# Spectral-mixing chunks: the modes' loads move from SP's queue to Pool's, and two small changes at the start of the inverse transform

## The chip, the cores and the metric

One core of one Trainium2 chip runs the whole program in one launch. The metric is the device time of that launch in microseconds (us), as the median of the runs shown. Everything is float32.

## The reference, cut to what matters

The input is x, 8 images of 64 channels of 256 x 256 pixels. Layer 0 (a shift convolution with attention) gives a new x, and layer 1 adds a spectral convolution to it:

```python
x = x + _L0_conv_ref(_gn(x), ...)
x = x + _L1_conv_ref(_gn(x), w1_real, w1_imag, w2_real, w2_imag)

# _L1_conv_ref: 32 x 32 low modes, at the top and at the bottom of the row axis
x_ft = jnp.fft.rfft2(x)
top = jnp.einsum('bixy,ioxy->boxy', x_ft[:, :, :m1, :m2], w1)
bot = jnp.einsum('bixy,ioxy->boxy', x_ft[:, :, -m1:, :m2], w2)
...
return jnp.fft.irfft2(out_ft, s=(h, w))
```

Layer 0's result is kept in an internal DRAM tensor (`x_scratch` in the trace). The change touches layer 1 alone.

## The kernel before, in words

Layer 1 is one block of five instruction streams: SP (which only issues DMAs), Pool, TensorE, ScalarE (ACT) and VectorE (DVE). They meet in semaphores. It has three stages.

**Forward transform.** SP loads layer 0's result in 64 tiles of 2 MB (8 channels of one image, two DMAs each). TensorE turns rows and columns into the 64 x 32 modes of each image, ACT stores them to a DRAM tensor (`modes_in`). The last image's modes are stored in two steps: rows 0 to 7 first (semaphore `first_stored`), the rest afterwards (`modes_stored`).

**Mixing.** For each of 2048 modes, TensorE multiplies the modes of all images by a 64 x 64 complex weight matrix. The modes are cut into 8 chunks of 256 (`2 * NCH` chunks). A chunk needs 2 MB of modes (`XM[j]`) and 8 MB of weights (`WT[j]`), in one of two buffers j. Before the change the modes come through SP's queue (the loop at L876 to L894) and the weights through Pool's (`weights`, L1400 to L1413: one DMA for the real part and one for the imaginary part). Chunk ch's loads are asked for when chunk ch - 2 has been multiplied (`mixed`), as its buffer is then free. The weights of chunk 0 and half of those of chunk 1 are asked for at once when the forward stage's buffers are free; the other half of chunk 1 and its modes wait for the last image's modes to be stored, since that store reads memory they overwrite. TensorE works a chunk in two halves (`mixed` counts halves, 16 in all); ACT and DVE evict each half, and ACT stores it to a DRAM tensor (`modes_out`). The two tables of the inverse transform (`irow`, `icol`) are loaded by SP behind the modes of chunk 4.

**Inverse transform.** The work is 64 tiles (8 images in reverse order, 8 groups of 8 channels), in 8 buffers `XW`. Tile 0 stayed in SBUF since the forward stage (`KEPT = 1`). SP loads tiles 1 to 4 when chunk 6 is mixed (L917 to L919) and from tile 5 on when chunk 7 is mixed (L925 to L932). Tile t of 8 or more waits until tile t - 8 has been stored (`stored`). Each image also needs its own mixed modes: the first image's come through a short way (`YF`), the others by `y_load`, in the same queue of SP. `y_load(1)`, for the second image, first waits until all mixed modes have been stored (`y_stored`) and stands behind tile 5. For each pair of channels (four pairs a tile), TensorE makes rows and columns, DVE adds the result to the tile in place (L1373, `added`), and Pool stores a tile when its four pairs are added (L1417 to L1420, two DMAs of 1 MB). DVE touches the second image's modes first in `mean(1)` (L1350), behind the eighth pair.

SP's and ACT's DMAs go through hardware queues (q1 and q10 in the profile), Pool's through a software queue (q0).

Of the kernel before, what the change touches and what calls it, by code (L numbers as in the profile page):

```python
# [27 lines left out]
P = 128  # L28
B, C, H, W = 8, 64, 256, 256
M1, M2 = 32, 32  # L30
# [18 lines left out]
KX = 2 * M1  # L49
CG = 8  # L50
NG = C // CG
# [64 lines left out]
def program(nc, x, w1m, b1m, w2m, b2m, sa1, sa2, gamma, beta, wr1, wi1, wr2, wi2, const, out):  # L116
    top = ExitStack()
    with top:
        def sem(name):
            return top.enter_context(nc.semaphore(name))  # L120
# [10 lines left out]
        out_rows = out.rearrange("b c h w -> h (b c) w")  # L131
# [26 lines left out]
        with ph:  # L158
            NX = 4
# [20 lines left out]
            T = table(ph, names)  # L180
# [562 lines left out]
        with ph:  # L743
# [35 lines left out]
            NRF = C // 2  # L779
# [17 lines left out]
            WT = [wide[:, i * C * MC:(i + 1) * C * MC].rearrange("p (o m) -> p o m", o=C) for i in range(2)]  # L797
            XM = [mid[:, (1 - i) * 2 * B * MC:(2 - i) * 2 * B * MC].rearrange("p (b m) -> p b m", m=MC) for i in range(2)]
            YS = [low[:, i * M2 * C:(i + 1) * M2 * C] for i in range(2)]
            w_loaded = [sem(f"mode_loaded{i}") for i in range(2)]  # L800
            p_loaded = [sem(f"mode_weights{i}") for i in range(2)]
            y_stored = [sem(f"mode_stored{i}") for i in range(2)]
            mixed, out_act, out_dve = sem("mode_mixed"), sem("mode_out_act"), sem("mode_out_dve")
# [35 lines left out]
            with nc.Block() as block:  # L839
# [20 lines left out]
                @block.sync  # L860
                def _(sp):
                    for n in ("frow", "fcol", "both", "ident"):
                        sp.dma_start(*TF[n]).then_inc(f_tab, 16)
                    for t in range(B * NG):
                        c, g = t // NG, t % NG * CG
                        if t >= NXF:

                            sp.wait_ge(sums_done, 2 * (t - NXF + 1))
                            sp.wait_ge(diff_done, 2 * (t - NXF + 1))
                            sp.wait_ge(sq_done, 4 * (t - NXF + 1))  # L870
                        for a in (1, 0):
                            sp.dma_start(XWF[t % NXF][:, a, :, :].rearrange("p c w -> p (c w)"),
                                         x1_rows[a * P:(a + 1) * P, c // 2, c % 2, g * W:(g + CG) * W]
                                         ).then_inc(f_loaded[t % NXF], 16)

                    for ch in range(2 * NCH):  # L876
                        s, cw, j = ch // NCH, ch % NCH, ch % 2
                        if ch == 0:

                            sp.wait_ge(modes_stored, (B - 1) * 48)  # L880
                            sp.wait_ge(first_stored, 48)
                            sp.wait_ge(f_row_done, B * NRF)
                            sp.wait_ge(tr_done, B * NRF)
                        if ch == 1:

                            sp.wait_ge(modes_stored, B * 48)
                        if ch >= 2:

                            sp.wait_ge(mixed, 2 * (ch - 1))
                        pos = cw * MC if s == 0 else KX * M2 - MC - cw * MC  # L890
                        sp.dma_start(XM[j][:, :, :], xm[:, :, pos:pos + MC]).then_inc(w_loaded[j], 16)
                        if ch == NCH:
                            for n in ("irow", "icol"):
                                sp.dma_start(*T[n]).then_inc(tab, 16)  # L894

                    def x_load(t):

                        c, c0 = B - 1 - t // NG, group_at(t % NG)
                        for a in (1, 0):
                            sp.dma_start(XW[t % NX][:, a, :, :].rearrange("p c w -> p (c w)"),  # L900
                                         x1_rows[a * P:(a + 1) * P, c // 2, c % 2, c0 * W:(c0 + CG) * W]
                                         ).then_inc(loaded[t % NX], 16)

                    def y_load(i):

                        if i >= 2:
                            sp.wait_ge(same_done, PIECES * (i - 1))
                            sp.wait_ge(cross_done, 4 * (i - 1))
                        if i == 1:
                            for j in range(2):  # L910
                                sp.wait_ge(y_stored[j], 2 * NCH * 64)
                            sp.wait_ge(y_first, 10 * 16)
                        c = B - 1 - i
                        sp.dma_start(YA[i % 2][:, :, :], yd[2 * c:2 * c + 2, :, :, :].rearrange("q k m c -> (q k) m c")
                                     ).then_inc(y_loaded[i % 2], 16)

                    sp.wait_ge(mixed, NRO - 2)  # L917
                    for t in range(KEPT, IN_W0):
                        x_load(t)  # L919

                    for j in range(2):
                        sp.wait_ge(y_stored[j], (2 * NCH - 1) * 64)
                    for q in range(2):
                        sp.dma_start(YF[q * C:q * C + 56, :, :], yd[2 * B - 2 + q, 0:56, :, :]).then_inc(y_first, 16)
                    sp.wait_ge(mixed, NRO)  # L925
                    for t in range(IN_W0, B * NG):
                        if t >= NX:

                            sp.wait_ge(stored[t % NX], t // NX * 32)
                        x_load(t)  # L930
                        if t == IN_W0 or t % NG == 3 and 0 < t // NG < B - 1:
                            y_load(t // NG + 1)  # L932

                @block.tensor
                def _(pe):
# [93 lines left out]
                    for r in range(NRO):  # L1029
                        s, h, j = r // (2 * NCH), r % 2, r // 2 % 2  # L1030
                        if h == 0:
                            pe.wait_ge(w_loaded[j], (r // 4 + 1) * 16)
                            pe.wait_ge(p_loaded[j], (r // 4 + 1) * 32 + 32 * j)
                        if r == 1:
                            pe.wait_ge(tr_out, B * NRF)
                            pe.wait_ge(var_done, B)
# [345 lines left out]
                def _(pool):  # L1382
# [17 lines left out]
                    def weights(ch, o0, o1):  # L1400
                        s, cw, j = ch // NCH, ch % NCH, ch % 2
                        for part in range(2):
                            pool.dma_start(WT[j][part:P:2, o0:o1, :], views[s][part][:, o0:o1, cw * MC:(cw + 1) * MC]
                                           ).then_inc(p_loaded[j], 16)

                    weights(0, 0, C)
                    weights(1, 0, C // 2)
                    pool.wait_ge(modes_stored, B * 48)
                    weights(1, C // 2, C)
                    for ch in range(2, 2 * NCH):  # L1410

                        pool.wait_ge(mixed, 2 * (ch - 1))
                        weights(ch, 0, C)  # L1413
                    for t in range(B * NG):
                        c, c0 = B - 1 - t // NG, group_at(t % NG)

                        pool.wait_ge(added, 4 * (t + 1))  # L1417
                        for a in range(2):
                            pool.dma_start(out_rows[a * P:(a + 1) * P, c * C + c0:c * C + c0 + CG, :],  # L1419
                                           XW[t % NX][:, a, :, :]).then_inc(stored[t % NX], 16)  # L1420
                    for q in range(NX):
                        pool.wait_ge(stored[q], B * NG // NX * 32)


# [23 lines left out]
```

## Time and profile before

| what | value |
|---|---|
| median of 3 runs | 2757.01 us (2754.14 to 2757.51) |
| profiled execution, device time | 2753.78 us |
| its span, first to last instruction | 2751.8 us |
| TensorE busy, share of the span | 78% |
| DVE, ACT, Pool busy | 74%, 51%, 35% |
| DMA, moved in all | 957.95 MB, mean 348 GB/s |

A page of the profile shows one execution. Its busy shares are means over stages with different limits, so the stage at hand is read from views of its own: a table of windows (busy time of each engine, granted TensorE clock, DMA share and GB/s in a stretch), the chain of work that ended last, the timeline of an engine or queue, and the DMA view (packets, bytes and share of each queue). In the DMA share, 1.00 to 1.05 is what the 16 DMA engines show when they are full, as packets overlap a little.

### The profile page before, as it was taken

The numbers are of one execution on the slowest core, as the hardware profiler recorded it, in microseconds if no ns is written. First come the engines' busy times: TensorE is split into PE (matmuls) and PEld (weight loads), VectorE is DVE, ScalarE is ACT, GpSimd is POOL, SyncE is SP. The second block draws the span as 40 slices with busy tenths as digits, with TensorE's granted clock in tenths as the row PEclk, the third lists the DMA queues.
The fourth block names the chain that finished last, engine by engine and source line by source line (L and its number), as shares of the span: only waits on it lengthen the run. The fifth ranks groups of instructions, "written<-read, shape, count | busy, mean of one in ns | idle before, by whom it ended". The sixth has DMA issues, their size and how long they took to land.

```text
span 2751.8 us, 34775 instructions
## 1 busy us (share of the span) xinstructions
PE 2146.9 (78%) x12978; PEld 1066.4 (39%) x12978; DVE 2031.2 (74%) x2280; ACT 1397.8 (51%) x1754; POOL 966.4 (35%) x557
## 2 busy tenths in 40 slices
PE   0000089999999999996999999956777999888894
PEld 0000033333333333332555555546775555444452
DVE  8999989999999999997988888840003665555452
ACT  1111178988889888985777777720001221221110
POOL 1000033566466456545765666621000222111121
PEclk9999999999999999998999999988898999999997
DMA  9999779999999999988777777779998999999999
GB/s 400 431 431 421 323 225 337 344 344 354 339 340 353 331 344 345 348 292 322 264 275 275 274 266 271 261 255 333 393 394 331 404 417 417 417 418 417 417 417 384
DMA packets 420187, 957.95 MB, mean 348 GB/s; under 512 B 13996, under 2 KB 326108, under 8 KB 375932
## 3 DMA queue, kind: packets, MB, share of 16 engines
q1 hardware_dynamic: 230332, 594.31, 57.5%
q0 software_dynamic: 52208, 201.95, 18.4%
q10 hardware_dynamic: 137488, 159.53, 17.3%
q8 instruction: 104, 1.70, 0.2%
q14 instruction: 55, 0.45, 0.0%
HBM read 662.00 MB, written 293.60 MB: 347 GB/s over the span
## 4 chain that ended last, share of the span: by engine, by line
PE 29%; DMA 15%; DVE 5%; issue 2%; another core or an unknown queue 0%; ACT 0%; SPq 0%; POOL 0%; ACTq 0%; DVEq 0%
DMA out<-arena 8%; PE psum L1075 8%; PE psum L956 8%; PE psum L1049 5%; PE psum L1004 4%; DMA arena<-modes_in 4%; PE psum L970 3%; DVE arena L1226 3%; DMA arena<-modes_out 2%; PE psum L1065 2%; DVE arena L1246 1%; DMA arena<-x_scratch 1%; DVE arena L1373 0%; DVE arena L1285 0%
## 5 line engine op out<-in xcount | busy, mean ns | idle before, releaser
L472 PE MATMUL psum<-mix_u,wcur 128*64 128x512 f32 x2048 | 880.0, 592 | 1.6 <-DVE mix_u L566 1.5
L472 PE MATMUL psum<-mix_v,wcur 128*64 128x512 f32 x2048 | 880.0, 592 | 0.0
L1075 PE MATMUL psum<-tab_irow_icol,inv_t 128*128 128x512 f32 x1024 | 492.1, 604 | 49.5 <-ACT inv_t L1197 45.6
L472 PEld LDWEIGHTS psum<-mix_u,wcur 128*64 128x64 f32 x2048 | 278.1, 136 | 589.4 <-issue 581.3
L1373 DVE TENSOR_TENSOR arena<-arena,psum 128x1024 f32<-128x1024 f32 x256 | 312.3, 1220 | 229.6 <-PE psum L1075 220.9
L1389 POOL TENSOR_TENSOR arena<-arena 128x1024 f32<-128x1024 f32 x128 | 350.2, 2744 | 227.3 <-PE psum L956 183.0
L384 POOL COPY mix_v<-mix_u 64x2321 f32<-64x2321 f32 x128 | 380.3, 2971 | 27.6 <-PE psum L472 19.7
L723 DVE SCALAR_TENSOR_TENSOR tiles<-psum,pcur,tiles 128x2048 f32<-128x2048 f32 x128 | 300.5, 2348 | 45.7 <-PE psum L472 45.3
L511 ACT ACTIVATE tiles<-tiles,pcur 128x2048 f32<-128x2048 f32 x128 | 268.1, 2095 | 104.3 <-DVE tiles L730 99.3
L288 DVE BATCH_NORM_STATS2 stats<-tiles 128x6 f32<-128x512 f32 x512 | 305.3, 676 | 13.2 <-DMA tiles<-x 13.0
L730 DVE SCALAR_TENSOR_TENSOR tiles<-tiles 128x2048 f32<-128x2048 f32 x128 | 311.5, 2434 | 4.0
L1419 POOL DMA_DIRECT2D out<-arena x128 | 115.3, 905 | 564.8 <-DVE arena L1373 564.8
L1197 ACT ACTIVATE inv_t<-psum 128x256 f32<-128x256 f32 x256 | 97.2, 383 | 422.0 <-PE psum L1065 422.0
L956 PE MATMUL psum<-arena,tab_frow_fcol_both_ident 128*64 128x512 f32 x1024 | 261.7, 632 | 31.4 <-DVE arena L1226 31.4
L1096 ACT ACTIVATE arena<-arena 128x1024 f32<-128x1024 f32 x256 | 269.8, 1054 | 26.6 <-DMA arena<-x_scratch 24.2
L472 PEld LDWEIGHTS psum<-mix_v,wcur 128*64 128x64 f32 x2048 | 278.2, 136 | 0.0
L486 ACT ACTIVATE mix_v<-mix_u 64x2322 f32<-64x2322 f32 x128 | 273.8, 2139 | 3.1
L1075 PEld LDWEIGHTS psum<-tab_irow_icol,inv_t 128*128 128x128 f32 x1024 | 197.5, 194 | 193.1 <-issue 131.2
L1226 DVE TENSOR_TENSOR arena<-arena 128x1024 f32<-128x1024 f32 x128 | 254.8, 1992 | 1.7 <-DMA arena<-x_scratch 1.3
L499 ACT ACTIVATE tiles<-mix_u,pcur 128x2048 f32<-128x2048 f32 x128 | 254.5, 1988 | 0.1
L1049 PE MATMUL psum<-arena 128*16 128x64 f32 x4096 | 169.6, 356 | 90.7 <-issue 55.6
L396 PE MATMUL psum<-raw,s_ones_dmask_spread_npix 128*128 128x24 f32 x4 | 1.0, 386 | 297.9 <-PEq L211 297.9
(186 smaller groups left out, 2065.1 us busy)
## 6 DMA issues: line engine op xcount, KB each, us to landing
arena<-x_scratch SPq DMA_DIRECT2D x254, 1024.0 KB, 8.9
mix_u<-x SPq DMA_DIRECT2D x120, 1280.0 KB, 9.3
tiles<-x SPq DMA_DIRECT2D x64, 2048.0 KB, 12.4
x_scratch<-tiles ACTq DMA_DIRECT2D x128, 1024.0 KB, 9.1
out<-arena POOLq DMA_DIRECT2D x128, 1024.0 KB, 41.8
arena<-L_conv_w_real POOLq DMA_DIRECT2D x7, 4096.0 KB, 22.2
arena<-L_conv_w_imag POOLq DMA_DIRECT2D x7, 4096.0 KB, 31.0
arena<-modes_in SPq DMA_DIRECT2D x8, 2048.0 KB, 32.9
```

Of the source, the lines that this page charges most:

```text
L288: last = nc.vector.bn_stats(stats[:, at:at + 6], XT[t % NX][:, q * 512:(q + 1) * 512])
L384: nc.gpsimd.tensor_copy(V[n % NV][C:P, 0:k], U[n % NU][C:P, SHIFT:SHIFT + k]).then_inc(up_done, 1)
L472: last = nc.tensor.matmul(bank(k * 4 + q, 512, C, e * C), wcur[j][:, e, m * C:(m + 1) * C], taps[e][:, r0:r0 + 2, m:m + W], start=(m == 0) ...
L486: nc.scalar.activation(V[n % NV][0:C, 0:k], U[n % NU][C:P, 0:k], ACT.Copy).then_inc(low_done, 1)
L723: nc.vector.scalar_tensor_tensor(out=G[n % 4][:, :], in0=psum[:, k * SC:(k + 1) * SC], scalar=pcur[j][:, 3:4], in1=G[n % 4][:, :], op0=ALU ...
L730: nc.vector.scalar_tensor_tensor(out=G[n % 4][:, :], in0=G[n % 4][:, :], scalar=1.0, in1=XC[n % 4][:, :], op0=ALU.add, op1=ALU.mult, accum ...
L956: last = nc.tensor.matmul(bank(n % 4, 512, C, par * C), frow[:, par, :], ED[n // 2 % NE][par][:, n % 2 * 2:n % 2 * 2 + 2, :], start=True, ...
L1049: last = nc.tensor.matmul(psum[32 * k:32 * k + 2 * B, at:at + C], XM[j][:, :, kx * M2 + ky], WT[j][:, :, kw * M2 + ky], start=True, stop=True)
L1075: last = nc.tensor.matmul(bank(n % 2 * 2 + a), TS[n % 2][:, a * P:(a + 1) * P], icol, start=True, stop=True)
L1226: v.tensor_tensor(ED[h % NE][0][:, :, :], XWF[t % NXF][:, 0, half, :], XWF[t % NXF][:, 1, half, :], ALU.add).then_inc(sums_done, 1)
L1373: nc.vector.tensor_tensor(xw, xw, psum[:, n % 2 * 1024:n % 2 * 1024 + 1024] .rearrange("p (a k) -> p a k", a=2), ALU.add).then_inc(added, 1)
L1389: nc.gpsimd.tensor_tensor(ED[h % NE][1][:, :, :], XWF[t % NXF][:, 0, half, :], XWF[t % NXF][:, 1, half, :], ALU.subtract).then_inc(diff_do ...
```

## The change

Five edits.

1. The modes' loads of the 8 chunks leave SP's queue for Pool's. In Pool's queue each chunk's modes now stand ahead of its weights, and count on the weights' semaphore `p_loaded`; `w_loaded` goes away. Chunk 0's modes stand between chunk 0's weights and the first half of chunk 1's; Pool therefore waits for `first_stored` ahead of that half.
2. The tables `irow` and `icol` are asked for right behind the forward stage's tiles.
3. In the inverse stage `y_load(1)` stands behind tile 7 (`NX - 1`) and no longer behind tile 5, so the loads of tiles 6 and 7 no longer wait for `y_stored`.
4. Tile 0 is stored by pairs of channels: eight DMAs of 256 KB, two behind each of its four additions, in place of two of 1 MB behind the fourth.
5. The counts on `stored[0]` are raised to match (by 96).

```diff
-            w_loaded = [sem(f"mode_loaded{i}") for i in range(2)]
...
-                    for ch in range(2 * NCH):
-                        s, cw, j = ch // NCH, ch % NCH, ch % 2
-                        if ch == 0:
-
-                            sp.wait_ge(modes_stored, (B - 1) * 48)
-                            sp.wait_ge(first_stored, 48)
-                            sp.wait_ge(f_row_done, B * NRF)
-                            sp.wait_ge(tr_done, B * NRF)
-                        if ch == 1:
-
-                            sp.wait_ge(modes_stored, B * 48)
-                        if ch >= 2:
-
-                            sp.wait_ge(mixed, 2 * (ch - 1))
-                        pos = cw * MC if s == 0 else KX * M2 - MC - cw * MC
-                        sp.dma_start(XM[j][:, :, :], xm[:, :, pos:pos + MC]).then_inc(w_loaded[j], 16)
-                        if ch == NCH:
-                            for n in ("irow", "icol"):
-                                sp.dma_start(*T[n]).then_inc(tab, 16)
+                    for n in ("irow", "icol"):
+                        sp.dma_start(*T[n]).then_inc(tab, 16)
...
-                            sp.wait_ge(stored[t % NX], t // NX * 32)
+                            sp.wait_ge(stored[t % NX], t // NX * 32 + (96 if t % NX == 0 else 0))
                         x_load(t)
-                        if t == IN_W0 or t % NG == 3 and 0 < t // NG < B - 1:
+                        if t == NX - 1 or t % NG == 3 and 0 < t // NG < B - 1:
                             y_load(t // NG + 1)
...
-                            pe.wait_ge(w_loaded[j], (r // 4 + 1) * 16)
-                            pe.wait_ge(p_loaded[j], (r // 4 + 1) * 32 + 32 * j)
+                            pe.wait_ge(p_loaded[j], (r // 4 + 1) * 48 + 32 * j)
...
+                    def modes(ch):
+                        s, cw, j = ch // NCH, ch % NCH, ch % 2
+                        pos = cw * MC if s == 0 else KX * M2 - MC - cw * MC
+                        pool.dma_start(XM[j][:, :, :], xm[:, :, pos:pos + MC]).then_inc(p_loaded[j], 16)
+
                     weights(0, 0, C)
+                    pool.wait_ge(modes_stored, (B - 1) * 48)
+                    pool.wait_ge(first_stored, 48)
+                    modes(0)
                     weights(1, 0, C // 2)
                     pool.wait_ge(modes_stored, B * 48)
+                    modes(1)
                     weights(1, C // 2, C)
                     for ch in range(2, 2 * NCH):
 
                         pool.wait_ge(mixed, 2 * (ch - 1))
+                        modes(ch)
                         weights(ch, 0, C)
                     for t in range(B * NG):
                         c, c0 = B - 1 - t // NG, group_at(t % NG)
 
+                        if t == 0:
+                            for k in range(0, CG, 2):
+
+                                pool.wait_ge(added, k // 2 + 1)
+                                for a in range(2):
+                                    pool.dma_start(out_rows[a * P:(a + 1) * P, c * C + c0 + k:c * C + c0 + k + 2, :],
+                                                   XW[0][:, a, k:k + 2, :]).then_inc(stored[0], 16)
+                            continue
```

## Rows read from the trace of the kernel before

**Rows 1.** Windows: stretch, us, busy PE PEld DVE ACT POOL, PEclk, DMA share, GB/s

```profile
1890.00:2060.00 170.00, 121.22 (x2916) 114.91 (x2907) 14.87 (x11) 13.04 (x11) 18.84 (x12) 0.89 1.02 394
2130.00:2720.00 590.00, 540.62 (x1476) 283.99 (x1477) 329.97 (x281) 120.07 (x274) 110.61 (x123) 0.96 1.02 415
```

**Rows 2.** Windows of 10 us, same columns, where the DMA engines are not full

```profile
1790.00:1800.00 10.00, 10.00 (x59) 5.33 (x60) 9.76 (x19) 8.14 (x15) 6.43 (x3) 1.00 0.00 0
...
1820.00:1830.00 10.00, 10.00 (x92) 10.00 (x91) 2.12 (x6) 3.27 (x8) 1.22 (x2) 1.00 1.02 387
...
1870.00:1880.00 10.00, 10.00 (x256) 9.66 (x248) 1.40 (x1) 1.33 (x1) 0.00 (x0) 0.99 0.80 274
1880.00:1890.00 10.00, 10.00 (x261) 9.86 (x254) 1.65 (x1) 1.55 (x1) 1.92 (x1) 1.00 0.39 72
...
2090.00:2100.00 10.00, 1.97 (x50) 1.66 (x41) 1.22 (x1) 1.02 (x1) 0.00 (x0) 0.78 0.95 320
2100.00:2110.00 10.00, 3.60 (x7) 2.07 (x8) 4.35 (x5) 5.00 (x6) 0.00 (x0) 0.50 0.68 270
2110.00:2120.00 10.00, 10.00 (x26) 5.27 (x25) 4.88 (x4) 1.53 (x4) 0.00 (x0) 0.87 0.73 306
2120.00:2130.00 10.00, 9.89 (x29) 4.98 (x27) 5.44 (x6) 2.42 (x6) 2.92 (x4) 1.00 0.63 226
```

**Rows 3.** Chain that ended last, in mixing: start us, us, what

```profile
1831.06 35.43 DMA arena<-modes_in
1866.73 37.93 PE psum L1049 x759
...
2033.71 34.10 DMA arena<-modes_in
```

**Rows 4.** DMA view of the span: issues, KB each, median us to landing

```profile
arena<-modes_in SPq DMA_DIRECT2D x8, 2048.0 KB, 32.9
...
modes_out<-arena ACTq DMA_DIRECT2D x64, 128.0 KB, 5.8
```

**Rows 5.** DMA view, 1850 to 1866: queue, packets, MB, share of 16 engines

```profile
q0 software_dynamic: 1295, 5.14, 80.6%
q1 hardware_dynamic: 1297, 1.31, 23.1%
```

**Rows 6.** DMA view, 1888 to 1894, same columns

```profile
q0 software_dynamic: 3, 0.01, 0.7%
```

**Rows 7.** Timeline of mixing: start us, us, instruction [idle before <-releaser]

```profile
1815.71 1.71 POOL L1403 DMA_DIRECT2D arena<-L_conv_w_real  x1 [11.27 <-PE psum L970]
...
1847.63 1.10 POOL L1403 DMA_DIRECT2D arena<-L_conv_w_real  x1 [26.41 <-DMA modes_in<-arena]
...
1888.08 1.94 POOL L1403 DMA_DIRECT2D arena<-L_conv_w_real  x1 [37.97 <-PE psum L1049]
...
1923.71 1.79 POOL L1403 DMA_DIRECT2D arena<-L_conv_w_imag  x1 [12.29 <-issue]
...
2065.10 4.46 SPq L900 DMA_DIRECT2D arena<-x_scratch  x8
```

**Rows 8.** Timeline where mixing ends and the inverse begins, same columns

```profile
2092.00 1.68 SPq L900 DMA_DIRECT2D arena<-x_scratch  x2
...
2103.19 0.32 SPq L914 DMA_DIRECT2D arena<-modes_out  x1
...
2111.89 1.22 DVE L1373 TENSOR_TENSOR arena<-arena,psum 128x1024 f32<-128x1024 f32 x1 [5.65 <-PE psum L1075]
...
2120.29 1.78 POOL L1419 DMA_DIRECT2D out<-arena  x2 [76.04 <-DVE arena L1373]
...
2128.40 0.80 SPq L900 DMA_DIRECT2D arena<-x_scratch  x2
2128.49 0.21 DVE L1350 TENSOR_TENSOR arena<-arena,mrow 1x64 f32<-1x64 f32 x1
```

**Rows 9.** Stores of tile 0 (L1419, 2120 to 2122)

```profile
DMA to landing us min/median/max: 5.5/6.4/7.2
```

More of the change, by code:

```diff
@@ L1421, in _ @@
                     for q in range(NX):
-                        pool.wait_ge(stored[q], B * NG // NX * 32)
+                        pool.wait_ge(stored[q], B * NG // NX * 32 + (96 if q == 0 else 0))
 _INS = ["x", "L0_conv_mlp1_w", "L0_conv_mlp1_b", "L0_conv_mlp2_w", "L0_conv_mlp2_b", "L0_conv_sa1_w",
```

## The prediction, as it was put on record before the changed kernel ran

> **What bounds the kernel now.** I read the windows first. From 2130 to 2720 the DMA share is 1.02 at 415 GB/s, and in the steady part of mixing 1.02 at 394 GB/s, while TensorE is busy 541 of 590 us and 121 of 170 us [rows 1]. So the DMA engines bound both stages, and layer 1 ends when its bytes are through. What can be won is DMA time in which nothing moved. The finer windows show two such holes [rows 2]: 1870 to 1890 (274 and 72 GB/s) and 2090 to 2130 (320, 270, 306, 226 GB/s). The chain of waits then tells why the first is there. TensorE waited 35.43 us, from 1831.06 to 1866, for chunk 0's modes, though their weights had been on the way since 1815.71 [rows 3, 7]. The DMA view of that stretch gives the cause: SP's queue and Pool's got the same number of packets, 1297 and 1295, but 1.31 MB against 5.14 MB, as the modes' packets hold 1 KB and the weights' 4 KB [rows 5]. The modes get a fifth of the bytes, so 2 MB of modes and the weights behind them, chunk 1's among them, land nearly together (median 32.9 us for the modes, [rows 4]). Both buffers are then full, and the DMA stands until chunk 0 is mixed and chunk 2 is asked for at 1888.08 [rows 7].
>
> **Edit 1, start of mixing.** In Pool's single queue, chunk 0's weights come first (8.39 MB, the KB of the code in MB), then its modes (2.10 MB), and only then chunk 1. Pool's wait for `first_stored` now holds back the first half of chunk 1's weights until about 1831 (when SP passed the same wait, [rows 3]). That costs nothing: chunk 0's 8.39 MB at 387 GB/s [rows 2] take 21.7 us from about 1818 (2.3 us behind the issue of [rows 7]; an estimate), to 1840. Uncovered it would be a hole from the end of those weights on. The wait for the rest of the store, behind which chunk 1's modes and second half now stand, ends near 1848 as before [rows 7]; the first half, 4.19 MB or 10.8 us, lies in front of it, behind the modes.
> Chunk 0 is in when its 10.49 MB and the last image's store (2.1 MB) are through: 12.6 / 0.387 = 32.5 us, 1850.5 instead of 1866.7. It takes 21.3 us to mix (1866.73 to the request at 1888.08, [rows 3, 7]), so chunk 2 is asked for at 1872. Chunk 1 is in after 23.1 MB, about 1877. The queue is not empty at 1872, and the hole closes. Its worth: in 1870 to 1890 3.46 MB moved [rows 2], at 394 GB/s [rows 1] it would have been 7.88; 4.42 / 0.394 = **11.2 us**. Bounds: nothing, if chunk 0 is no earlier, and 14 if the slow stretches on either side go too.
>
> **Edit 1, the six later turnovers.** A chunk needs 10.49 MB of loads and 1.05 MB of stores (eight of [rows 4]'s 128 KB), 29.3 us at 394 GB/s; mixing takes 21.3 to 24 us (chunk 7: landed at 2067.8, mixed at 2092.0, [rows 3, 8]). So chunk ch is asked for 5 to 8 us before chunk ch - 1 has landed. Against this stands how long Pool's queue takes to begin: the weights issued at 1888.08 had moved 3 packets by 1894 [rows 6, 7], nearly 6 us. Before, SP's modes filled those 6 us; now nothing does once the queue runs dry. Lead and delay are about equal, so I take zero. The bounds are 9 us lost, if each of six turnovers stands for 1.5 us, and as much won, if mixing's 394 GB/s came up to the inverse's 415 (5% of 176 us, [rows 1]). Issue costs Pool at most 1.9 us a DMA [rows 7], eight times, and Pool has nothing else to do in mixing.
>
> **Edit 2.** The tables are 384 KB, 1.0 us at 394 GB/s. They move out of mixing to where the DMA carries nothing (1790 to 1800, 0 GB/s, [rows 2]): **1.0 us** won. Nothing stands behind them in SP's queue until chunk 6 is mixed.
>
> **The end of mixing.** Because every chunk now has 5 to 8 us of lead, tiles 1 to 4 (8.4 MB, asked for with chunk 6 mixed; at 2065.10 before, [rows 7]) start while more of chunk 7's weights are open, where the lead was 2.7 us (2065.10 to 2067.8). They share the engines, chunk 7 lands some us later than alone, and the tiles are in before mixing ends. I take **2 us lost** (0 to 5).
>
> **Edits 3 and 4, start of the inverse stage.** Count from M, the end of mixing (2092.0 before). Before, 1122 of the 1660 a full 40 us would have carried at 415 GB/s (sums of the four rows of ten us, in units of 10 KB) moved from 2090 to 2130 [rows 2]: 5.4 MB short, 13 us. After: the loads of tiles 5 to 7 (6.3 MB), `y_load(1)` (1.05) and the last small stores (0.65) follow each other without the wait that held tiles 6 and 7 until 2103.19 [rows 8], 8.0 MB or 19.3 us. The first pair is added at M + 21.1 (2111.89 + 1.22) instead of the tile stored at M + 28.3 (2120.29), so tile 0's 2.1 MB leave, and tile 8's load (before at M + 36.4, 2128.40) follows at about M + 32. By M + 36.5, when tile 1's store is due (behind its eighth addition, as `mean(1)` at 2128.49 is, [rows 8]), 12.2 MB or 29.4 us of work is done; 7.1 us stay open. 13 - 7.1 = **5.9 us**; I take 5.5, between 0 (the pairs bring no earlier load) and 8. Of this edit 3 alone earns little: without it tiles 6 and 7 would be in by M + 26, also ahead of need. Edit 3 also puts `y_load(1)` behind 4.2 MB more, 10 us later, to about M + 22; DVE needs it at M + 36.5, so it costs nothing; uncovered, DVE's later additions and all stores would wait for it. Pool's eight issues take 0.9 us each as the two of tile 0 do (1.78 us for two, [rows 8]), inside the 2.15 us of a pair.
> The two 1 MB stores of tile 0, issued 0.9 us apart, landed 5.5 and 7.2 us after their own issue [rows 9], the second 2.6 us behind the first: the fixed part of the one overlaps the other. The Trainium skill, "DMA: Bandwidth & Descriptors", section "Bandwidth", speaks against edit 4: it asks for DMAs of 1 MiB or more, and its fit (2.0 us plus bytes / 436 GB/s) makes a 256 KB store 2.6 us. By that, eight in series would end at about M + 42, later than before. The row shows an overlap, so I keep my sum and make of the series a rival.
>
> **Sum.** 11.2 + 0 + 1.0 - 2 + 5.5 = 15.7 us. From 2130 on the DMA is full and its bytes are the same, so what is saved ahead of it arrives at the end. The profiled execution's 2753.8 us becomes 2738.1. It lies 3.2 us under the median of 2757.0, so the median becomes **2741.3 us**.
>
> **Rivals.**
> - *Turnovers stand open.* Each chunk waits for Pool's slow start: lead 5 to 8 us against nearly 6 [rows 6]. At 1.5 us in six turnovers 9 us go, 2750. For: that one start. Against: it fell on an empty queue; here the queue still holds the previous weights.
> - *Which queue carries the modes makes no difference.* Mixing keeps its length, as chunk 0 lands no earlier (its modes late behind `first_stored`, or their share of the engines as small as before), and only the start of the inverse is won: 2757.0 - 5.5 = 2751.5. Against: 1.31 MB in 16 us is the share of a second queue [rows 5], and there is none now. The Trainium skill, "DMA: Bandwidth & Descriptors", section "Issuing engines are not separate DMA queues", would have it so: DMAs of all queues run on the same 16 engines, and the choice saves only issue time.
> - *Slower: Pool's queue takes no more.* At 1923.71 Pool issued the imaginary weights of chunk 3 only after 12.29 us in which it waited for nothing that the profile shows, until chunk 2's had landed [rows 7]: with 8 MB open, 4 more were not taken. If 2 MB of modes fill that room too, a chunk's loads start only when the previous chunk has landed, and each of seven turnovers stands for nearly 6 us [rows 6]: 2741.3 + 41 = 2782. It decides if less than 10 MB may be open (4 of the previous chunk, 2 of modes, 4 of real weights). Against: at the start 12 MB were taken at once (the row at 1815.71 begins four issues without a wait).
> - *The second image's modes come late* behind tiles 6 and 7: the margin is 14 us; if it fails, the inverse starts with a stall of its size, about 2748.
> - *Slow pairs.* A store of 1 MB landed after 5.5 us [rows 9], of which 2.5 are its bytes at 415 GB/s, so some 3 us are fixed (an estimate). If eight stores of 256 KB ran in series at 3.6 us each, tile 0 would be gone at M + 50 instead of M + 36.4, and its 5.5 us won become about 5 us lost: 2752. Against: the overlap in that row.
> - *More than I count:* if tiles 1 to 4 don't delay chunk 7 and mixing's rate rises, 2 and some 6 of the 9 us more, 2733.
>
> **How the numbers follow.** Forecast 0.58, with its own range of 2734 to 2748; turnovers 0.13; no difference 0.11; slow pairs 0.03; slower 0.06; late modes 0.04; more 0.05. About 0.2%, 5.5 us, is what a measurement of this kernel can tell from no change: faster means below 2751.5. Faster: 0.58 + 0.05 + 0.04 + 0.09 of the turnovers + 0.04 of no difference = 0.80; same 0.04 + 0.07 + 0.03 less 0.01 = 0.13; slower 0.06 and that 0.01, for what I don't see, 0.07. The range of 2731 to 2755 leaves out the slower rival and the ends of the others.
>
> **What would show it.** In the profile after: TensorE starts chunk 0 near 1850; no window below 380 GB/s between 1870 and 1890; chunks every 28 to 29.5 us, so mixing ends between 2072 and 2082; the first store of tile 0 some 21 us behind that, tile 8's load at about M + 32; and 415 GB/s from there to the end. Wrong would be: windows below 350 GB/s at each turnover, or chunk 0 still at 1866, or DVE waiting at L1350 for the second image.

## The result, and the profile after

The changed kernel takes 2750.43 us (median of 15 runs) against 2757.72 us before: ratio 0.9972 (0.9965 to 0.9979), that is 7.7 us less. Forecast were 15.7 us less (2741.3), so the direction was right and the size twice too large; the time lies inside the stated 2731 to 2755, but outside the forecast's own 2734 to 2748. The profiled execution took 2748.08 us; its span is 2746.3 us, 5.5 under that of before. (Below, a gain in us is 1 less the ratio, times 2757.7.)

First the windows, as in [rows 2]: stretch, us, busy PE, PEld, DVE, ACT, POOL, PEclk, DMA share, GB/s.

```profile
1870.00:1880.00 10.00, 5.78 (x140) 5.06 (x131) 1.23 (x1) 1.02 (x1) 1.15 (x1) 0.96 1.02 391
1880.00:1890.00 10.00, 8.19 (x204) 8.18 (x208) 0.00 (x0) 0.00 (x0) 3.56 (x2) 0.70 1.01 391
...
2060.00:2070.00 10.00, 3.07 (x76) 3.05 (x80) 0.00 (x0) 0.00 (x0) 0.00 (x0) 0.50 1.01 426
2070.00:2080.00 10.00, 9.96 (x250) 9.63 (x245) 1.60 (x1) 1.37 (x1) 0.00 (x0) 0.99 1.00 406
2080.00:2090.00 10.00, 8.35 (x204) 7.67 (x194) 0.00 (x0) 0.00 (x0) 0.00 (x0) 1.00 0.64 119
2090.00:2100.00 10.00, 0.00 (x0) 0.00 (x0) 1.25 (x2) 1.02 (x1) 0.00 (x0) 0.71 0.90 344
2100.00:2110.00 10.00, 5.45 (x12) 3.16 (x13) 5.31 (x6) 5.38 (x7) 0.00 (x0) 0.61 1.01 425
2110.00:2120.00 10.00, 10.00 (x30) 5.32 (x29) 5.36 (x6) 1.54 (x4) 5.69 (x8) 1.00 0.58 235
2120.00:2130.00 10.00, 9.75 (x28) 4.89 (x27) 6.94 (x7) 3.77 (x7) 1.76 (x2) 1.00 0.83 316
2130.00:2140.00 10.00, 10.00 (x30) 5.44 (x29) 6.39 (x7) 3.50 (x6) 2.12 (x2) 1.00 0.85 279
```

The hole of 1870 to 1890 is closed: 391 GB/s twice, where [rows 2] had 274 and 72. But a new one stands at 2080 to 2090, 119 GB/s, where the DMA was full before; and 2130 to 2140 is at 279. TensorE's timeline (start us, us, instruction, idle before and who ended it) shows where the new hole comes from:

```profile
1854.02 12.12 PE L1030 MATMUL psum<-arena 128*16 128x64 f32 x295 [20.27 <-DMA arena<-modes_in]
...
2031.45 17.11 PE L1030 MATMUL psum<-arena 128*16 128x64 f32 x417 [8.98 <-DMA arena<-L_conv_w_imag]
...
2066.93 17.31 PE L1030 MATMUL psum<-arena 128*16 128x64 f32 x416 [13.27 <-DMA arena<-L_conv_w_imag]
2085.89 4.11 PE L1030 MATMUL psum<-arena 128*16 128x64 f32 x96 [1.64 <-issue]
```

Chunk 0 starts at 1854.0, 36.2 us behind the first weights (issued at 1817.81 in this execution), not 51 as in [rows 3, 7]. Up to chunk 6 (2031.45) the lead is kept. Chunk 7, however, starts 35.5 us behind chunk 6, and TensorE waits 13.27 us for its weights. The DMA queues say who had the engines meanwhile. SP's timeline, with the loads of tiles 1 to 4 at 2053.69, tiles 5 to 7 at 2090.06 and tile 8 at 2120.77:

```profile
2053.69 4.00 SPq L882 DMA_DIRECT2D arena<-x_scratch  x8
...
2090.06 3.19 SPq L882 DMA_DIRECT2D arena<-x_scratch  x6
...
2120.77 34.88 SPq L882 DMA_DIRECT2D arena<-x_scratch  x8
```

And the DMA views of 2054 to 2056, 2058 to 2066 and 2064 to 2066 (queue, packets, MB, share of 16 engines):

```profile
q0 software_dynamic: 190, 0.78, 99.5%
...
q1 hardware_dynamic: 363, 2.67, 79.3%
q10 hardware_dynamic: 128, 0.52, 15.9%
q0 software_dynamic: 58, 0.20, 6.2%
...
q1 hardware_dynamic: 115, 0.84, 98.9%
q0 software_dynamic: 4, 0.02, 2.0%
```

Until 2056 Pool's queue, with chunk 7's weights, has the engines alone. From 2058 on, with the tiles in SP's queue, only 58 packets of weights pass in 8 us, 0.20 MB: they trickle, while SP's queue gets 363 packets and 2.67 MB. Near the end 4 weight packets go in 2 us, with 2.0% of the 16 engines' time, a third of one engine. A weight packet by itself took 0.17 us (190 in two us at 99.5% of the engines), so the last ones came at a third of an engine's pace. That is what one engine would show that is behind the others and gives its packets in turn to the weights and to the tiles, whose packets take 0.28 us in the mean (363 in 8 us at 79.3%); the views don't tell the engines apart, so this is a reading. The tiles, the first of which DVE adds to at 2117.69, go ahead on all the others, and TensorE stands still for the rest of chunk 7's weights. Mixing ends at 2090.06, 272.2 us behind the first weights, against 276.3 before. The tiles are in soon after 2080, and with nothing else to load the DMA stands until mixing ends: the hole has moved.

Pool's timeline of the first turnover answers to [rows 6] and the row at 1923.71 of [rows 7]:

```profile
1876.93 1.15 POOL L1390 DMA_DIRECT2D arena<-modes_in  x1 [19.26 <-PE psum L1030]
1882.13 1.79 POOL L1384 DMA_DIRECT2D arena<-L_conv_w_real  x1 [4.05 <-issue]
1883.92 1.77 POOL L1384 DMA_DIRECT2D arena<-L_conv_w_imag  x1
```

The modes are taken at once, but the real weights only 4.05 us later, at the moment when the previous chunk has landed (TensorE starts it at 1881.81); the other five turnovers have 3.8 to 7.8 us there. The modes' 2 MB fill most of that time: from 1870 to 2030 no window of 10 us is below 372 GB/s, and the lowest, 2030 to 2040 behind the wait of 7.8 us, moved 354.

### The profile page after: what moved, and what is told of

It reads as the page before. It is cut to its first block, busy times and chain, and to the rows that moved or that the text cites. A ratio compares the mean times of both kernels' runs of the same rounds, so it can differ in the third digit from the quotient of the medians.

```text
span 2746.3 us, 34772 instructions
## 1 busy us (share of the span) xinstructions
PE 2147.0 (78%) x12978; PEld 1067.2 (39%) x12978; DVE 2030.7 (74%) x2280; ACT 1398.1 (51%) x1754; POOL 981.4 (36%) x571
## 4 chain that ended last, share of the span: by engine, by line
PE 28%; DMA 16%; DVE 6%; issue 2%; POOL 1%; SPq 0%; ACT 0%; ACTq 0%; DVEq 0%
DMA out<-arena 8%; PE psum L1056 8%; PE psum L938 7%; PE psum L986 4%; DMA arena<-L_conv_w_imag 4%; PE psum L952 3%; PE psum L1030 3%; DVE arena L1207 3%; DMA arena<-modes_out 2%; PE psum L1046 2%; DVE arena L1227 1%; DMA arena<-x_scratch 1%; DMA modes_in<-arena 0%; DVE arena L1266 0%; DVE arena L1354 0%
## 5 line engine op out<-in xcount | busy, mean ns | idle before, releaser
L384 POOL COPY mix_v<-mix_u 64x2321 f32<-64x2321 f32 x128 | 375.9, 2937 | 29.9 <-PE psum L472 22.0
## 6 DMA issues: line engine op xcount, KB each, us to landing
tiles<-x SPq DMA_DIRECT2D x64, 2048.0 KB, 12.4
```

The costliest lines, as they stand in the source:

```text
L384: nc.gpsimd.tensor_copy(V[n % NV][C:P, 0:k], U[n % NU][C:P, SHIFT:SHIFT + k]).then_inc(up_done, 1)
```

## The experiments

The theory (*the hole moved*): edit 1 closes the hole at chunk 0, but a chunk's lead of 5 us or more lets tiles 1 to 4 push chunk 7's weights aside, and the time comes back as a hole behind the tiles. Its rivals: Pool's queue loses it at the turnovers; the inverse stage's edits cost it; or mixing never gained it. All were timed against the kernel before on the same chip; W is the issue of the first weights and M the end of mixing. M - W and 7 - 6, the time from TensorE's start of chunk 6 to its start of chunk 7, are from the one profiled execution of each kernel, whose own time stands in the last column; 7 - 6 is given where all modes are in Pool's queue.

| kernel | median us | ratio (95%) | M - W | 7 - 6 | profiled us |
|---|---|---|---|---|---|
| changed kernel | 2750.43 | 0.9972 (0.9965 to 0.9979) | 272.2 | 35.5 | 2748.08 |
| edits 1 and 2 alone | 2752.91 | 0.9982 (0.9974 to 0.9991) | 269.4 | 33.7 | 2746.43 |
| edits 3 to 5 alone | 2757.52 | 1.0002 (0.9993 to 1.0010) | 277.6 | | 2756.72 |
| changed, tile 0 stored whole | 2753.57 | 0.9987 (0.9977 to 0.9997) | 264.1 | 30.2 | 2742.21 |
| changed, tiles wait for chunk 7 | 2745.32 | 0.9957 (0.9944 to 0.9969) | 262.0 | 30.2 | 2742.65 |
| changed, tiles in Pool's queue | 2746.23 | 0.9956 (0.9943 to 0.9969) | 271.9 | 30.3 | 2746.23 |
| before, tiles wait for chunk 7 | 2760.36 | 1.0004 (0.9996 to 1.0013) | 276.1 | | 2760.32 |
| edits 1 and 2, tiles wait | 2749.33 | 0.9968 (0.9955 to 0.9981) | 265.3 | 28.9 | 2749.89 |
| changed, wait, two tiles by pairs | 2744.23 | 0.9950 (0.9937 to 0.9963) | 263.3 | 29.2 | 2743.70 |
| changed, wait, modes split | 2744.17 | 0.9950 (0.9936 to 0.9964) | 263.0 | | 2742.46 |
| changed, wait behind tile 1 | 2748.21 | 0.9966 (0.9955 to 0.9976) | 268.2 | 34.6 | 2748.36 |
| all that helped | 2742.29 | 0.9942 (0.9928 to 0.9956) | 261.9 | | 2742.29 |

### The two halves of the change, each alone

Edits 1 and 2 alone: the diff ahead of the prediction without its changes to `y_load`, to Pool's stores and to `stored`.

> Edits 1 and 2 alone; the inverse stage as before. Theory (the hole moved): the hole of 1870 to 1890 closes, but tiles 1 to 4 then take the DMA engines while chunk 7's weights are still open, so chunk 7 lands late and a hole opens behind those tiles. From the first weight issue to the end of mixing 272 us (276.3 before, 272.3 in the changed kernel); time 2 to 4 us under the kernel before. Rival (mixing brings its full 11 us, and the inverse stage's edits gave it back): 10 to 12 us under the kernel before.

Measured 5.0 us won (2.5 to 7.2): above the theory's 2 to 4 by the midpoint, and far from the rival's 10 to 12. M - W is 269.4; the hole stands at the end here too (172 GB/s in the ten us ahead of M).

Edits 3 to 5 alone, on the kernel before:

> Edits 3 to 5 alone, on the mixing of before. Theory (the hole moved): tile 8's load comes 5.5 us earlier relative to the end of mixing, but the DMA is short again around tile 1's store, so 3 us are won, between 2 and 5. Rival (mixing brings its full 11 us and these edits cost): 3 us or more slower than the kernel before.

Measured nothing: 0.6 us slower, between 1.9 won and 2.8 lost. Neither expectation held. Tile 8's load did come earlier, at M + 31.9 and not M + 36.4, but the windows show what became of it. The kernel before, three windows from its M + 20 on and the 90 us behind its M:

```profile
2112.00:2122.00 10.00, 10.00 (x29) 5.32 (x28) 5.80 (x5) 1.92 (x5) 1.71 (x2) 0.97 0.54 228
2122.00:2132.00 10.00, 9.75 (x28) 4.89 (x27) 6.25 (x7) 3.38 (x6) 1.83 (x3) 1.00 0.79 282
2132.00:2142.00 10.00, 10.00 (x30) 5.44 (x29) 7.13 (x6) 3.89 (x7) 2.12 (x2) 1.00 1.01 370
...
2092.00:2182.00 90.00, 75.35 (x203) 39.98 (x204) 49.23 (x44) 22.09 (x43) 13.76 (x16) 0.91 0.89 347
```

And the kernel with edits 3 to 5 alone:

```profile
2117.06:2127.06 10.00, 10.00 (x29) 5.32 (x29) 6.11 (x5) 1.92 (x5) 5.71 (x8) 1.00 0.52 209
2127.06:2137.06 10.00, 9.75 (x28) 4.97 (x27) 6.18 (x7) 3.38 (x6) 1.77 (x2) 1.00 0.78 303
2137.06:2147.06 10.00, 10.00 (x30) 5.22 (x29) 7.00 (x6) 3.89 (x7) 2.12 (x2) 1.00 0.86 302
...
2097.06:2187.06 90.00, 75.12 (x204) 39.73 (x205) 49.57 (x44) 22.42 (x44) 18.01 (x22) 0.91 0.91 355
```

The second ten us rise from 282 to 303, the third fall from 370 to 302: tile 8 is loaded earlier, and then the DMA is short until more tiles are stored. Over 90 us the mean goes from 347 to 355 GB/s, 1.7 us of 90 at 415.

The changed kernel with tile 0 stored whole (edit 4 undone):

```diff
-                        if t == 0:
-                            for k in range(0, CG, 2):
...
-                            continue
```

> The changed kernel with tile 0 stored whole (edit 4 undone; edits 1 to 3 stay). Theory (the pairs bring tile 8's load forward, but the DMA is short again ahead of tile 1's store): 2 to 4 us slower than the changed kernel, tile 8's load 5 to 6 us later. Rival (edit 3 is what shortens the start of the inverse, the pairs nothing): within 1 us of the changed kernel.

Measured 3.6 us under the kernel before, so 4.1 above the changed kernel, at the theory's upper end (tile 8's load at M + 35.7, 5 us later). Against edits 1 and 2 alone (5.0 won) edit 3 shows no gain. The intervals of these pairs overlap: that edit 4 brings something here is likely, not shown, and edit 3 brings nothing measurable.

The profile of this kernel is of the fastest of its twelve executions, 11.4 us under their median, and holds something else:

```profile
2028.39 12.00 PE L1030 MATMUL psum<-arena 128*16 128x64 f32 x289 [6.83 <-DMA arena<-L_conv_w_imag]
...
2058.54 17.40 PE L1030 MATMUL psum<-arena 128*16 128x64 f32 x416 [7.07 <-DMA arena<-L_conv_w_imag]
```

Its mixing is that of the changed kernel, and SP asked for the four tiles just as early (2051.53, with chunk 6 mixed). Yet chunk 7 starts 30.2 us behind chunk 6, TensorE waits 7.07 us and not 13.27, and the ten us ahead of M moved 349 GB/s where the changed kernel's profile has 118. From 2056 to 2060, 4.5 us behind SP's request, only 11 weight packets were left; in the changed kernel from 4.3 us behind it on there were 58. So the hole at the end comes in some executions and not in others: 35.5, 33.7 and 30.2 us in three profiles of the same mixing. The times agree with that. The three kernels of this mixing scatter with a standard deviation of 3.8 to 4.9 us, the kernel before with 2.0 to 2.7, and the kernels below in which all four tiles wait with 2.0 to 3.3. What leaves more or fewer packets for the end was not found.

### Keeping the tiles behind chunk 7

```diff
                     sp.wait_ge(mixed, NRO - 2)
+                    sp.wait_ge(p_loaded[1], NCH * 48 + 32)
                     for t in range(KEPT, IN_W0):
                         x_load(t)
```

> The changed kernel, and SP waits for chunk 7's modes and weights to land before it asks for tiles 1 to 4. Theory (the hole moved): chunk 7 lands some 28.5 us behind chunk 6 and not 35, mixing ends 265 to 267 us behind the first weight issue, no window between there and 30 us ahead of it is under 380 GB/s, and the time is 5 to 7 us under the changed kernel, 2743 to 2745. Rival (turnovers in Pool's queue, where the real weights are taken only when the previous chunk has landed, cost what was won): the six turnovers stay, mixing ends 270 us or later, and the time is within 2 us of the changed kernel.

Measured 2745.3 us, 11.9 us under the kernel before: the wait wins 4.1 us more than the change itself (5.1 by the medians; the two intervals overlap a little), though SP asks for the tiles later. That is at or under the lower end of the theory's 5 to 7. TensorE's timeline and the windows of this kernel:

```profile
2029.65 11.97 PE L1031 MATMUL psum<-arena 128*16 128x64 f32 x289 [5.50 <-DMA arena<-L_conv_w_imag]
...
2059.84 17.04 PE L1031 MATMUL psum<-arena 128*16 128x64 f32 x416 [7.36 <-DMA arena<-L_conv_w_imag]
```

```profile
2050.00:2060.00 10.00, 2.64 (x68) 2.31 (x62) 1.23 (x1) 1.02 (x1) 0.00 (x0) 0.75 0.89 327
2060.00:2070.00 10.00, 10.00 (x252) 9.76 (x253) 0.00 (x0) 0.00 (x0) 0.00 (x0) 0.91 0.92 359
2070.00:2080.00 10.00, 9.41 (x236) 8.86 (x232) 1.64 (x1) 1.53 (x1) 0.00 (x0) 1.00 1.01 411
2080.00:2090.00 10.00, 1.56 (x40) 1.17 (x32) 1.22 (x1) 1.02 (x1) 0.00 (x0) 0.79 1.02 296
```

Chunk 7 starts 30.2 us behind chunk 6 instead of 35.5, TensorE waits 7.36 us instead of 13.27, and the window of 119 GB/s is gone. What was not foreseen is the small price in its place: around 2060 the DMA is short (327 and 359 GB/s) while SP sees the landing and its first packets come. M - W fell to 262.0, by 10.2 us; 5.3 of these are the step from chunk 6 to chunk 7 in these two executions, the rest differs between executions as mixing's rate does (below).

The same on the kernel before, which has the modes in SP's queue:

```diff
                     sp.wait_ge(mixed, NRO - 2)
+                    sp.wait_ge(w_loaded[1], NCH * 16)
+                    sp.wait_ge(p_loaded[1], NCH * 32 + 32)
```

> The kernel before (modes in SP's queue, no other edit), with SP waiting for chunk 7's modes and weights before it asks for tiles 1 to 4. Theory (edit 1 closes the hole of 1870 to 1890, and the wait only keeps it closed at the end): the hole stays here, tiles 1 to 4 lose 4 us of start, chunk 7 lands 1 to 2 us earlier, and the time is within 3 us of the kernel before. Rival (the wait by itself is what the waiting kernel won, whichever queue carries the modes): 5 us or more under the kernel before.

Measured 1.1 us slower (1.1 won to 3.6 lost): the wait by itself brings nothing, as the theory had it. The hole at chunk 0 is there, as its windows show:

```profile
1880.00:1890.00 10.00, 10.00 (x257) 9.85 (x253) 1.37 (x1) 1.30 (x1) 0.00 (x0) 1.00 0.59 114
1890.00:1900.00 10.00, 10.00 (x257) 9.70 (x252) 1.66 (x1) 1.63 (x1) 3.69 (x2) 1.00 0.65 222
```

Edits 1 and 2 with the wait, without edits 3 to 5:

> Edits 1 and 2 with SP's wait for chunk 7, the inverse stage as before (edits 3 to 5 undone). Theory (mixing brings 11 us once its end is mended, the inverse stage's edits some 2): mixing ends 262 us behind the first weight issue and the time is 2747 to 2749, 2 to 4 us above the run with the wait and all edits. Rival (the inverse stage's edits bring the 5.5 us forecast when mixing is mended): 2751 or more.

Measured 2749.3 us, 8.8 under the kernel before (5.2 to 12.4), 3.9 better than the same without the wait. So edit 1 with its end mended brings 8.8, not 5.0, and edits 3 to 5 some 3 on top (2745.3), though these two intervals overlap. The time is 0.3 us above the theory's 2747 to 2749, the 3 us within its 2 to 4; the theory's 11 us for mixing lie within the interval of the 8.8.

A dose between: one tile of the four ahead of the wait.

```diff
                     for t in range(KEPT, IN_W0):
+                        if t == 2:
+                            sp.wait_ge(p_loaded[1], NCH * 48 + 32)
                         x_load(t)
```

> The changed kernel, with SP waiting for chunk 7's loads between tile 1 and tile 2: one tile of the four (2.1 MB) is asked for while chunk 7's weights are open. Theory (each tile asked for ahead of chunk 7's landing delays it by its own bytes at most, 5 us a tile): mixing ends 264 to 268 us behind the first weight issue, between 262 with none ahead and 272 with four, and the time lies at or up to 2 us above the run in which all four wait. Rival (that the tiles share the engines with chunk 7 isn't what makes it late, but the wait shifts something else): as the changed kernel, 2749 to 2752.

Measured 2748.2 us, between the two (2745.3 and 2750.4) but 2.9 above the waiting kernel, more than the 2 foreseen; its interval overlaps both of theirs. Its TensorE timeline:

```profile
2032.73 11.96 PE L1032 MATMUL psum<-arena 128*16 128x64 f32 x289 [6.17 <-DMA arena<-L_conv_w_imag]
...
2067.34 17.05 PE L1032 MATMUL psum<-arena 128*16 128x64 f32 x416 [11.85 <-DMA arena<-L_conv_w_imag]
```

Chunk 7 starts 34.6 us behind chunk 6 in this profile, 4.4 us later than in the waiting kernel's (a tile's own bytes at 415 GB/s are 5.1 us): one tile of 2.1 MB can be enough to make it late. What one tile costs against four can't be told from single profiles, as four tiles alone gave 30.2 to 35.5.

The other way to the same order: the loads of tiles 1 to 4 in Pool's queue behind chunk 7's weights, with semaphores of their own.

```diff
+                    pool.wait_ge(mixed, NRO - 2)
+                    for t in range(KEPT, IN_W0):
...
+                            pool.dma_start(XW[t % NX][:, a, :, :].rearrange("p c w -> p (c w)"),
...
+                                           ).then_inc(x_first[t], 16)
```

> The changed kernel, with the loads of tiles 1 to 4 in Pool's queue, behind chunk 7's weights, instead of SP's. Theory (the hole moved because two queues share by packets, and the tiles' packets of 8 KB take more than the weights' of 4 KB): in one queue chunk 7 lands first without SP's waiting, mixing ends 260 to 263 us behind the first weight issue, and the gap of SP's wait (278 GB/s in ten us of the run before) is not there: 1 to 3 us under that run, 2742 to 2744. Rival (chunk 7 is late for another reason, such as its weights being taken late by Pool's queue): mixing ends 268 us or later and the time is that of the changed kernel, 2748 to 2752.

Measured 2746.2 us, as good as the wait but not better; the 1 to 3 us hoped for did not come. M - W in its profile is 271.9, against the expected 260 to 263. The chain of waits has chunk 7's last load as

```profile
2036.26 28.17 DMA arena<-L_conv_w_imag
```

so chunk 7 landed at 2064.43, 29.9 us behind chunk 6 (whose landing let the real weights in at 2034.52): chunk 7 is not late in this order. The ten us lie earlier: chunk 6 was mixed 241.7 us behind W in this execution (2058.03 - 1816.32), 235.9 in the changed kernel's (2053.69 - 1817.81). From 1890 to 2050 the DMA moved 382 GB/s here, 391 in the changed kernel's profile and 397 in the waiting kernel's, with the same instructions in that stretch. M - W of one profile therefore carries some 5 us that are the execution's and not the kernel's, and 7 - 6 as much again where tiles are asked for early. What the order of the tiles is worth rests on the timed ratios: 4.1 us by the wait, 3.9 without edits 3 to 5, and 4.4 by Pool's queue.

### The turnovers, and what is left of the start

The waiting kernel with the modes of chunks 2 to 7 back in SP's queue:

```diff
+                    for ch in range(2, 2 * NCH):
...
+                        sp.dma_start(XM[j][:, :, :], xm[:, :, pos:pos + MC]).then_inc(w_loaded[j], 16)
...
                         pool.wait_ge(mixed, 2 * (ch - 1))
-                        modes(ch)
                         weights(ch, 0, C)
```

> The changed kernel with SP's wait for chunk 7, but only the modes of chunks 0 and 1 in Pool's queue; those of chunks 2 to 7 back in SP's. Theory (all that edit 1 brings lies at chunk 0; the six later turnovers cost the same in either queue): the time is within 2 us of the run with the wait and all modes in Pool's queue, 2744 to 2748, and the 160 us behind 1890 move 385 to 397 GB/s in either. Rival (Pool's queue, which takes the real weights only when the previous chunk has landed, stands at each turnover for some 0.6 us, and that is what is missing of the 12 us forecast): 3 to 4 us under the run with the wait, 2740 to 2742.

Measured 2744.2 us: inside the theory's 2744 to 2748, at its edge, and 1.9 us under the waiting kernel by ratio, which is less than the two intervals can tell from nothing. Its window of mixing's steady part:

```profile
1892.00:2050.00 158.00, 117.00 (x2815) 110.51 (x2809) 14.46 (x11) 12.98 (x11) 16.88 (x10) 0.92 1.03 398
```

398 GB/s is one above the expected 385 to 397 and one above the waiting kernel's 397. Within these intervals, all that edit 1 brings lies at chunks 0 and 1.

The waiting kernel with tile 1 stored by pairs too:

```diff
-                        if t == 0:
+                        if t <= 1:
...
-                                pool.wait_ge(added, k // 2 + 1)
+                                pool.wait_ge(added, 4 * t + k // 2 + 1)
```

> The changed kernel with SP's wait for chunk 7, and tile 1 stored by pairs as tile 0 is. Theory (what edit 4 moves forward leaves the DMA short again until tile 1's store): the windows from 30 to 60 us behind the end of mixing rise from 280, 318, 366 to 330 or more each, and the time is 2 to 3 us under the run with the wait, 2742 to 2743. Rival (small stores cost as much as they bring): within 1 us of the run with the wait, or above it.

Measured 2744.2 us, 1.9 us under the waiting kernel by ratio and 1.1 by median: between theory and rival. The windows from 30 to 60 us behind M are 311, 311 and 363 GB/s, not 330 each as the theory wanted. It stays open whether the second tile's pairs bring anything.

All that helped, together (the last two edits on the waiting kernel):

> What helped, together: modes of chunks 0 and 1 in Pool's queue and the others in SP's, SP's wait for chunk 7 ahead of tiles 1 to 4, tiles 0 and 1 stored by pairs, edits 2 and 3. Theory (the three gains lie in different places and add up: split modes some 2 us, tile 1's pairs some 2 us, each under the run with the wait alone): 15 to 17 us under the kernel before, ratio 0.9938 to 0.9946. Rival (both small gains were chance between runs): 12 us under, ratio 0.9955 or above.

Measured 2742.3 us, ratio 0.9942 (0.9928 to 0.9956), 16.0 us under the kernel before and 8.3 under the changed one. This is inside the theory's 15 to 17, and the best version; the rival's 12 (0.9955) lies at the edge of the interval, so the sum of the two small gains is likely, not certain.

## Why the prediction was wrong

**The start of mixing** held. Forecast was that the hole of 1870 to 1890 closes and is worth 11.2 us; the windows moved 391 GB/s there instead of 173 on average, 4.36 MB or 11.1 us at 394. Chunk 0 started 36.2 us behind the first weights, forecast 34.8. Part of the time saved there was handed back later.

**The end of mixing** is the step that failed: "2 us lost (0 to 5)". Of the 8.0 us between the forecast 15.7 and the measured 7.7, 5.2 are missing in edits 1 and 2: forecast 11.2 + 1.0 - 2 = 10.2 us, measured 5.0 (2.5 to 7.2). With the tiles behind chunk 7 the same edits bring 8.8 (5.2 to 12.4), so the early tiles cost some 4 us (3.9 and 4.1 by the two pairs with and without the wait, 4.4 by Pool's queue) on top of what the wait itself costs around 2060; the 3.4 us that are then still missing to 12.2 are within the interval. In the profile of the changed kernel the hole is larger: the ten us ahead of M moved 388 GB/s before and 118 after, 2.7 MB or 6.5 us at 415 GB/s; in the profile with tile 0 stored whole it is nearly absent. The kind of loss was foreseen (shared engines, chunk 7 later, tiles in before mixing ends), its size was not worked out. I had seen that tiles 1 to 4 would now meet more of chunk 7's weights. What I didn't do is apply my own reading of [rows 5], that the queues get as many packets as each other, to the last of these weights: by the reading above, an engine that still has some gives every second packet to a tile, with packets twice as large, and chunk 7 is in only with its last packet. The Trainium skill states the rule, in "DMA: Bandwidth & Descriptors", section "Queues, rings and completion order": an engine goes round the queues it has work for, one packet at a time. The 1297 packets against 1295 of [rows 5] agree with it, and so do the 4 weight packets of 2064 to 2066, at a third of one engine. By it the modes were the losers at chunk 0, and the last of the weights at chunk 7.

**Edits 3 and 4** are the second step that missed: forecast 5.5 us (0 to 8), measured nothing alone (1.9 won to 2.8 lost) and 2.8 to 3 on the changed or mended mixing, where the intervals of both pairs overlap. Tile 8's load came as early as forecast (M + 30.7; about M + 32 was forecast). But I counted the DMA as full from M + 36.5 on. It is not: the ten us from M + 40 on carried 235 to 318 GB/s in the profile of every kernel with pairs and 362 to 381 in those without. There tile 8's load, which used to fill that time beside tile 1's store, is already in. The rule of the Trainium skill that was weighed against edit 4 ("DMA: Bandwidth & Descriptors", section "Bandwidth": DMAs of 1 MiB or more; the fit beside it stands in the section "Anatomy of one DMA — SWDGE (gpsimd) path") is not what showed: the eight small stores were gone by M + 30.7, not by the M + 42 of a series. That edit 3 earns little and that `y_load(1)` behind tile 7 costs nothing were right; DVE's `mean(1)` (2125.20 in the profile after) shows no wait.

**The turnovers** were taken at zero, and are: 391 GB/s in mixing's steady part against 394 in [rows 1], with 382 to 397 in other profiles of these queues. The reason was another than mine. The slower rival's mechanism did appear (real weights not taken until the previous chunk had landed, up to 7.8 us), but the modes were taken, and the 2 MB covered most of it. **The tables** moved to 1779.78 as forecast; their 1 us is below what the runs can show. **That what is saved ahead of 2130 arrives at the end** held: in the profiles 1815 to 2090 went from 376 to 380 GB/s and 2090 to 2150 from 311 to 331, together 2.3 MB or 5.5 us at 415 GB/s, and the spans differ by 5.5 us.

**Four rivals** came nearer in time than the forecast, and none for the reason that it had. *Turnovers stand open* (2750) hits the measured 2750.4 by luck: its windows below 350 GB/s at each turnover are not there. *Slow pairs* (2752) would have had tile 0 gone at M + 50, not by M + 30.7. *No difference* (2751.5) has chunk 0 landing no earlier, but it started 15 us earlier. The section of the Trainium skill named beside it ("Issuing engines are not separate DMA queues") says that the choice of the queue saves only issue time; the rate in mixing did stay the same, but which bytes come first changed, and with it chunk 0's start. *Late modes* (2748) would have stalled DVE, which did not wait.

## What to carry to other kernels

When a transfer that others wait for runs beside one that nobody needs yet, look at the size of the packets in the two queues: equal numbers of packets mean unequal bytes, and the last packets of the needed transfer, for which everything waits, can suffer most. Put them in one queue in the order of need, or let the second wait until the first has landed; here the wait of one line was worth as much as half the change. And when a hole in a full resource is closed, follow the saved time to the next place where two stages overlap, and price that place as carefully as the hole.

## What the runs showed of the hardware

- Pool's queue took a chunk's modes at once but its real weights only 3.8 to 7.8 us later, when the previous chunk had landed, while both weights of a chunk were then taken together. At the start of mixing in the kernel before it took 12 MB without a wait. Which quantity is limited was not tried.
- The same instructions in mixing's steady part (1890 to 2050) moved 382 to 397 GB/s in the profiles of five kernels.
- Beside four tiles of 2.1 MB, asked for some 20 us behind the last weights, the next chunk started 30.2, 33.7 or 35.5 us behind the one before, in three profiles of the same mixing; in the slowest of them 58 of the last packets of weights, 0.20 MB, took 8 us.
